# Expert weights and routing in small pieces inside the attention steps, with the last eight tiles routed between expert units

### Which function is being tuned?

```python
x = layernorm(x + conv_block(x))                       # x: 32 x 64 tokens, 128 wide
x = layernorm(x + cross_attention(x, ctx_1024, ...))   # 16 heads of 64, causal
x = layernorm(x + ffn(x))

def ffn(x):
    scores = sigmoid(x @ gate_w.T)                     # 32 experts
    sc = scores + e_bias
    group_scores = top_k(sc.reshape(T, 8, 4), 2)[0].sum(-1)
    # keep the best 4 of 8 groups, then the best 6 experts in them
    topk_w = take(scores, topk_idx); topk_w = topk_w / (topk_w.sum() + 1e-20) * 2.5
    h = relu(einsum("th,eih->tei", x, up_w)) ** 2 * combine[:, :, None]
    moe = einsum("tei,ehi->th", h, down_w)
    return moe + relu(x @ shared_up_w.T) ** 2 @ shared_down_w.T
```

### Which lines change?

The loops over attention steps and expert groups are unrolled. The weights come in ten groups, seven spread over steps 5 to 9, 14 and 15, three in the draining steps. Routing is three objects: tiles 0 to 3 in steps 8 to 11, tiles 4 to 7 in steps 12 to 15, and tiles 8 to 15 between units 14 to 34. Each is a generator that gives one or two dependent VectorE operations at a time. The sigmoid becomes an exponential on ScalarE, an addition on GpSimd and a reciprocal on VectorE. The first nine units are issued inside the three draining steps. For this the buffers and PSUM banks are laid out anew. The two VectorE products of a unit are as before, but for their buffers.

```diff
-        SHARE_UNITS = (3, 9, NC - 2)
-        H_BANKS, SHARE_BANKS, DOWN, FIN = (0, 1, 6), (2, 3, 7), 4, 5
+        DOWN, FIN = 6, 7
+        MARKS_LATE, LOGITS_LATE, ROUTE_LATE = (0, 9), (0, 12), (0, 13)
+        ROUTING_LATE = range(14, NC + 17)
+        DRAIN_UNITS = (0, 1, 2, 3, 5, 7, 9)
+        SHARE_UNITS = {2: (1, 16), 3: (1, 17)}
...
+        WEIGHT_GROUPS = ((0, 4), (4, 4), (8, 2), (10, 4), (14, 4), (18, 4), (22, 4), (26, 4), (30, 4), (34, 2))
+        WEIGHTS_AT = {5: (0,), 6: (1,), 7: (2,), 8: (3,), 9: (4,), 14: (5,), 15: (6,), 16: (7, 8), 17: (9,)}
...
+        def units_of(unit, n, half):
+
+            for c in range(DRAIN_UNITS[2 * (n - NT) + half], DRAIN_UNITS[2 * (n - NT) + half + 1]):
                 unit(0, c)
...
 +            def router(k):
+
+                w = routings[k]
+                val, grp, one = w.val, w.grp, w.one
+                dve.wait_ge(pool_plus1, k + 1)
+                nc.vector.reciprocal(w.val_ap[0], w.val_ap[2]).then_inc(dve_score, 1)
+                yield
...
+                yield from best_cut(w, TOPG, grp(3), G, grp(5), grp(6))
+                dve.wait_ge(pool_marks, 8 if k == 2 else 4)
+                yield from best(w, TOPG, G, grp(4), grp(5), grp(6), grp(7), grp(9))
...
+            def some_routing(n, count):
+
+                if 8 <= n < NT:
+                    for _ in range(count):
+                        next(routers[n // TPG - 2], None)
...
+            def unit(g, c):
+                if c < NRC:
+                    weighted(g, c)
+                inner(g, c)
+                if g * NC + c in ROUTING_LATE:
+                    next(routers[2], None)
...
+                n = q * ATT_SLOTS + s
                 if t.live and s % 2 == 0:
+                    some_routing(n, 1 + s // 2)
                     queries(1)
+                    some_routing(n, 1)
                     queries(3)
+                    some_routing(n, 1)
...
+                some_routing(n, 2 - s % 2)
                 if t1.live and s % 2:
                     sums()
                 if t3.live:
                     residual()
+                some_routing(n, 1)
                 if t3.live:
                     x2()
+                if n >= NT:
+                    units_of(unit, n, 0)
...
+                if n in (11, 15):
+                    some_routing(n, 30)
+                if n >= NT:
+                    units_of(unit, n, 1)
...
 # TensorE
+                def weights_turned(k):
...
+                    first, count = WEIGHT_GROUPS[k]
+                    for i in range(count):
+                        last = tr(bank(6)[:, i * P:(i + 1) * P], nat[:, first + i, :], ident)
+                    last.then_inc(pe_wffn, 1)
+
+                weights_of(n, 0, weights_turned)
+                if n >= NT:
+                    units_of(unit, n, 0)
...
-                    for k in range(s * WEIGHTS // LAGS, (s + 1) * WEIGHTS // LAGS):
-                        if k >= 3:
-                            pe.wait_ge(act_whi, 3 * (k - 2))
-                        for i in range(4):
-                            n = 4 * k + i
-                            nat = up_nat[:, n, :] if n < NC else down_nat[:, (n - NC) * P:(n - NC + 1) * P]
-                            last = tr(bank(k % 3)[:, i * P:(i + 1) * P], nat, ident)
-                        last.then_inc(pe_wffn, 1)
```

More of the change, by code:

```diff
@@ L192, in decoder @@
[L192 to L199, removed]
+        n_e, n_g = TPG * E, TPG * G
@@ new lines, in decoder, with __init__, val, grp @@
+        r_more = sb("r_more", [P, 2 * n_g + 8 * TPG])
+        u_room, wo_room = (a[:, :, :].rearrange("p j d -> p (j d)") for a in (u_sb[:, NT // 2:, :], wo_sb))
+        v_room, v_rest = (v[:, :, :].rearrange("p h d -> p (h d)") for v in v_sl)
+        class Routing:
+            def __init__(self, nt, val, grp, eight, one, c3):
+                self.nt, self.val_ap, self.grp_ap, self.one_ap = nt, val, grp, one
+                self.eight = eight.rearrange("p (t n) -> p t n", n=8)
+                self.c3 = c3.bitcast(BF16).rearrange("p (t k e) -> p t k e", t=nt, k=3)
+            def val(self, i, n=E):
+                return self.val_ap[i][:, 0:self.nt * n].rearrange("p (t e) -> p t e", e=n)
+            def grp(self, i):
+                return self.grp_ap[i].rearrange("p (t g) -> p t g", g=G)
+            def one(self, i, n=None):
+                ap = self.one_ap[:, i, :]
+                return ap.unsqueeze(2).broadcast_to([P, self.nt, n]) if n else ap
@@ new lines, in decoder @@
+        four = Routing(TPG, [u_room[:, i * n_e:(i + 1) * n_e] for i in range(8)],
+                       [late[:, 6 * D + i * n_g:6 * D + (i + 1) * n_g] for i in range(8)] + [r_more[:, i * n_g:(i + 1) * n_g] for i in range(2)],
+                       r_more[:, 2 * n_g:], r_1_sb[:, :, :], late[:, 0:3 * n_e // 2])
+        eight = Routing(2 * TPG, [a[:, i * 2 * n_e:(i + 1) * 2 * n_e] for a in (u_room, wo_room) for i in range(4)],
+                        [v_room[:, i * 2 * n_g:(i + 1) * 2 * n_g] for i in range(10)], v_rest[:, 0:16 * TPG],
+                        v_rest[:, 16 * TPG:24 * TPG].rearrange("p (i t) -> p i t", i=4), v_room[:, 20 * n_g:20 * n_g + 3 * n_e])
@@ L202, in sems @@
+        routings, first_tile = (four, four, eight), (0, TPG, 2 * TPG)
+        one_col = sb("one_col", [P, 1])
         def sems(names):
@@ L240, in four_heads, with att_steps @@
             return slice(8 * (k // 2) + k % 2, 8 * (k // 2) + 8, 2)
[L242 to L250, removed]
+        def att_steps(step):
+            for n in range(NT + LAGS):
+                step(n // ATT_SLOTS, n % ATT_SLOTS)
         class Tile:
@@ L265, in cols, with weights_of, routed_at, ffn_steps @@
                 return bass.ds(self.n(width), count or width)
-        def ffn_steps(eng, unit, tail):
-            for c in range(NC):
+        WEIGHT_GROUPS = ((0, 4), (4, 4), (8, 2), (10, 4), (14, 4), (18, 4), (22, 4), (26, 4), (30, 4), (34, 2))
+        WEIGHTS_AT = {5: (0,), 6: (1,), 7: (2,), 8: (3,), 9: (4,), 14: (5,), 15: (6,), 16: (7, 8), 17: (9,)}
+        def weights_of(n, part, do):
+            for k in WEIGHTS_AT.get(n, ())[part:part + 1]:
+                do(k)
+        def routed_at(n):
+            return {7: 0, 11: 1}.get(n)
+        def units_of(unit, n, half):
+            for c in range(DRAIN_UNITS[2 * (n - NT) + half], DRAIN_UNITS[2 * (n - NT) + half + 1]):
                 unit(0, c)
-            with eng.Fori(1, NG) as g:
-                for c in range(NC):
-                    unit(g, c)
+        def ffn_steps(unit, tail, behind=0):
+            for n in range(DRAIN_UNITS[-1] - behind, NG * NC):
+                unit(n // NC, n % NC)
             tail()
@@ new lines, in marks @@
+            def marks(w, k):
+                if k:
+                    pool.wait_ge(act_x2t, 2 * NT)
+                nc.gpsimd.memset(w.val_ap[7], 1.0).then_inc(pool_marks, 1)
+                nc.gpsimd.memset(w.grp_ap[9], 1.0).then_inc(pool_marks, 1)
+                pool.wait_ge(pool_marks, 4 * k + 2)
+                for mark in (w.val(7), w.grp(9)):
+                    nc.gpsimd.memset(mark[:, :, 0:1], 0.0).then_inc(pool_marks, 1)
+            def unit(g, c):
+                pool.wait_ge(act_inhi, g * NC + (c + 1))
+                if some(g * NC + (c + 1 - 3)):
+                    pool.wait_ge(pe_down, g * NC + (c + 1 - 3))
+                tt(in_lo[c % 3], inner_sl[c % IN_SLOTS], f32(in_hi[c % IN_SLOTS]), ALU.subtract).then_inc(pool_inlo, 1)
+                if (g, c) == MARKS_LATE:
+                    marks(eight, 1)
+                if (g, c) == ROUTE_LATE:
+                    scores(2)
+                if c == LAG + 5 and g:
+                    norm_rstd(g - 1)
@@ L407, in step @@
                     tt(m, m, over(st[:, 3, :], [P, H, S], 2), ALU.mult).then_inc(pool_norm, 1)
[L408 to L417, removed]
-                    for k in range(s * WEIGHTS // LAGS, (s + 1) * WEIGHTS // LAGS):
[L420 to L426, removed]
+                n = q * ATT_SLOTS + s
+                if n == 7:
+                    marks(four, 0)
+                weights_of(n, 0, weights_rest)
+                weights_of(n, 1, weights_rest)
                 if t.live:
@@ L435, in step @@
                     tt(x2t_lo[:, t3.cols(P)], x2t[:, t3.cols(P)], f32(x2t_hi[:, t3.cols(P)]), ALU.subtract).then_inc(pool_x2lo, 1)
-                if isinstance(q, int) and q == 0:
+                if q == 0:
                     x1_bias(s)
[L439 to L462, removed]
+                if n >= NT:
+                    for c in range(max(DRAIN_UNITS[2 * (n - NT)] - 3, 0), max(DRAIN_UNITS[2 * (n - NT) + 2] - 3, 0)):
+                        unit(0, c)
+            att_steps(step)
+            ffn_steps(unit, lambda: norm_rstd(NG - 1), 3)
         @block.scalar
@@ L584, in _, with route, weights_rounded @@
-            att_steps(act, step)
-            route(LATE_TILES, 2)
+            def route(k):
+                w = routings[k]
```

(206 more changed lines are left out.)

435 lines of the change are left out of this document (168 added, 267 removed).

### What did one profiled run look like?

How to read it: one execution, slowest core, us unless ns; L and a number is a source line. 1 busy time by engine, 2 the same in 40 slices (tenths; PEclk the granted TensorE clock), 3 DMA queues, 4 the chain that set the end, 5 groups by cost and what they waited for, 6 DMA issues and landing times.

```text
span 413.6 us, 9988 instructions
## 1 busy us (share of the span) xinstructions
PE 355.7 (86%) x3665; PEld 289.6 (70%) x3665; DVE 302.2 (73%) x621; ACT 216.3 (52%) x448; POOL 239.7 (58%) x265
## 2 busy tenths in 40 slices
PE   0499687999999999999999967577779999999991
PEld 0345576899989999998999957445456776776760
DVE  3869767567666767666766568789998898888861
ACT  3444556453543546353544375363537687686771
POOL 0499826363535355462535476634448797897891
PEclk9999898999999999999999968868989999999997
DMA  3991000000000000000000000000000000000000
GB/s 91 362 266 28 7 8 8 8 8 4 11 5 10 6 6 6 6 0 0 0 0 0 2 0 2 0 2 0 0 1 1 2 1 25 0 16 9 0 25 25
DMA packets 11835, 9.86 MB, mean 24 GB/s; under 512 B 1401, under 2 KB 10402, under 8 KB 11810
## 3 DMA queue, kind: packets, MB, share of 16 engines
q1 hardware_dynamic: 11810, 9.53, 8.1%
HBM read 8.48 MB, written 1.05 MB: 23 GB/s over the span
## 4 chain that ended last, share of the span: by engine, by line
PE 44%; DVE 24%; POOL 14%; issue 8%; ACT 6%; DMA 1%; SPq 1%; DVEq 0%; POOLq 0%; ACTq 0%
PE psum L1001 6%; PE psum L1002 5%; PE psum L1003 5%; POOL att_a L431 5%; POOL att_a L407 4%; PE psum L1152 4%; PE psum L1174 4%; PE psum L1244 3%; DVE att_a L948 3%; PE psum L1245 3%; PE psum L1246 3%; PE psum L1266 2%; ACT att_a L546 2%; DVE cst L865 2%; PE psum L1032 2%
## 5 line engine op out<-in xcount | busy, mean ns | idle before, releaser
L458 POOL TENSOR_TENSOR parts<-att_b,parts 128x512 fp32r<-128x512 f32 x72 | 92.0, 1291 | 38.1 <-ACT parts L620 30.1
L599 ACT ACTIVATE att_a<-psum 128x512 f32<-128x512 f32 x72 | 42.9, 599 | 35.1 <-PE psum L1003 34.3
L1001 PE MATMUL psum<-parts 128*128 (+2 forms) x160 | 52.4, 328 | 4.2 <-ACT att_d L527 3.1
L961 DVE SCALAR_TENSOR_TENSOR att_b<-psum,att_a 128x512 f32<-128x512 f32 x72 | 49.4, 691 | 4.0 <-ACT att_a L599 0.9
L948 DVE TENSOR_TENSOR att_a<-psum,att_a 128x512 f32<-128x512 f32 x64 | 44.0, 688 | 11.0 <-ACT att_a L599 7.1
L620 ACT ACTIVATE parts<-att_b 128x512 fp32r<-128x512 f32 x72 | 44.9, 625 | 11.1 <-DVE att_b L961 11.1
L1002 PE MATMUL psum<-parts 128*128 (+2 forms) x160 | 49.8, 311 | 0.0
L1003 PE MATMUL psum<-parts 128*128 (+2 forms) x160 | 49.7, 310 | 0.0
L431 POOL TENSOR_TENSOR att_a<-att_a,cst 128x1024 f32<-128x1024 f32 x16 | 30.5, 1904 | 32.0 <-DVE cst L911 32.0
L400 POOL TENSOR_TENSOR lnst<-lnst,eps 128x1 f32<-128x1 f32 x16 | 3.0, 189 | 72.2 <-DVE lnst L886 72.2
L1244 PE MATMUL psum<-parts 128*128 128x512 f32 x72 | 40.1, 556 | 1.5 <-POOL parts L458 0.8
(11 more groups left out here) (203 smaller groups left out, 843.3 us busy)
## 6 DMA issues: line engine op xcount, KB each, us to landing
x_sb<-x SPq DMA_DIRECT2D x4, 256.0 KB, 6.3
ctx<-ctx SPq DMA_DIRECT2D x16, 64.0 KB, 1.8
out<-att_d SPq DMA_DIRECT2D x4, 256.0 KB, 2.3
cst<-consts SPq DMA_DIRECT2D x1, 560.0 KB, 6.6
att_a<-L_xattn_Wq SPq DMA_DIRECT2D x1, 512.0 KB
att_a<-L_xattn_Wkv SPq DMA_DIRECT2D x1, 512.0 KB
att_c<-L_xattn_Wkv SPq DMA_DIRECT2D x1, 512.0 KB, 6.6
bv_b<-L_xattn_bkv SPq DMA_DIRECT2D x1, 512.0 KB, 8.0
```

Of the source, the lines that this page charges most:

```text
L458: tt(in_lo[c % 3], inner_sl[c % IN_SLOTS], f32(in_hi[c % IN_SLOTS]), ALU.subtract).then_inc(pool_inlo, 1)
L599: activation(relu_sl[c % 3], bank(H_BANKS[c % 3]), ACT.Relu).then_inc(act_relu, 1)
L961: stt(inner_sl[c % IN_SLOTS], bank(H_BANKS[c % 3]), 0.0, once, ALU.max, ALU.mult).then_inc(dve_inner, 1)
L1001: mm(out, w[0], v[0], start=True, stop=False)
```

### How long did it take before?

| | |
|---|---|
| median of 3 runs | 413.99 us (412.45 to 415.39) |
| the profiled execution's own time | 415.41 us |
| its span | 413.6 us |
| PE busy, granted clock over the span | 355.7 us (86%), 0.952 of 2.4 GHz |
| DVE, POOL, ACT busy | 302.2, 239.7, 216.3 us |

### What was expected?

TensorE was taken to bound attention and most expert units, VectorE the late routing between. Start of unit 9 at 270, five units 8, 21 units with routing 49, last 37 units 58, tail 14: 399 us, range 389 to 410.

### What happened to the run time?

The edit saved 0.63% of the run time.

The changed kernel takes 411.71 us, the median of 14 runs, against 414.15 us before (14 runs on the same chips): a ratio of 0.9937, 95% interval 0.9918 to 0.9956. It is faster by 0.6%, where 399 us were forecast. The profiled execution has a span of 409.5 us against 413.6 us.

A forecast was written before the change was run, and what follows sets the result against it.

The forecast's parts named there:

- The attention steps grow by some 9 us: Attention steps: transposes about 3 us, logits 1, routing about 5; last full step ends near 238 us instead of 229.
- The draining steps hold nine units and unit 9 starts near 270 us: Three draining steps after attention: they keep about 32 us but now hold nine units, so unit 9 starts near 270.
- Twenty-one units with the routing of eight tiles in 49 us: Expert units carrying the late routing: 29 us of products at 1.38 us each and about 20 us of routing.
- the sum itself: Whole kernel: 270 + 8 + 49 + 58 + 14 = 399 us.
- to the start of unit 9: Everything through attention and draining steps: unit 9 starts near 270 us.
- five units: Expert units following the start of unit 9, before the late routing: 1.58 us each, 8 us.
- 37 units and the tail: End of the kernel: the last 37 units need 58 us, the tail 14 us as before.
- the late routing of four tiles at about 18 us: Kernel before, 274.04 to 306.00 us: VectorE bounds; ten units need 13.8 us, so the routing cost about 18 us.
- The way to the other side: Attention steps and late routing: eight steps lose 3 us each, late routing costs 30; 428 us. Slower by over 1%: 0.06.

### Why was the prediction wrong?

**The main cause of the measured outcome.** The kernel became only 2.4 us faster (411.71 us against 414.15) because routing on VectorE was moved to places where TensorE waits for VectorE. Units of the expert part are counted from 0. Between the last full attention step and unit 9 the change gained 24.6 us. It lost 10.1 us in the attention steps, 6.3 of them to routing, and 10.7 us between units 9 and 37, where eight tiles are now routed. The cuts show the price of each routing. In the kernel before, VectorE's part of the routing of twelve tiles inside the draining steps cost only 4.1 us, though it is 20.4 us of VectorE work, since TensorE waited for ScalarE there. The routing of the last four tiles between units cost 12.2 us. In the changed kernel the routing of eight tiles inside the attention steps costs 10.2 us, and that of the last eight between units 15.2 us. If the parts add up, routing went from 16.3 to 25.4 us. That is 9 us dearer, and it takes back most of what the rest of the change brings, 2.4 + 9.1 = 11.5 us by the same sum. Of that, issuing nine units inside the draining steps is the greater part: with them put behind these steps alone, the kernel took 421.8 instead of 411.7 us.

**The attention steps grow by some 9 us: right in size, off in parts.** The forecast had the last full step end near 238 us; it ends at 239.01, 10.1 us later than before. It gave 4 us to transposes and logits and 5 us to routing pieces. With the routing cut to a reciprocal and a copy the step ends at 232.75 us, so routing takes 6.3 us, and about 3 us are left for the rest. The logits were counted as eight products and 1 us; for eight tiles they are 16 products and twice 1.08 us. The place of the cost was foreseen: TensorE waits for the evictions of the query products, 5.5 us in total from 135 to 240 us, against 1.1 us with the routing cut.

**The draining steps hold nine units and unit 9 starts near 270 us: nearly right.** It starts at 272.41 us, 33.4 us behind the last full step where 32 were forecast. What was missed is the join, the point at which TensorE needs the routing's result. The first instruction of the first draining step on TensorE is now a transposition of shares that needs the very last routing piece, so TensorE stood still for 3.73 us and then ran its products in 0.63 us instead of 0.39 for a while. The granted clock between 235 and 255 us is 0.83, against 1.00 from 95 to 235 us. The trace so agrees with the Trainium skill, "TensorE: Matmul & The Clock Gate", Part 1, by which the clock is gated by how busy TensorE has been. The kernel before is no better off there, with 0.82 from 235 to 255 us behind its own wait of 4.05 us.

**Twenty-one units with the routing of eight tiles in 49 us: close.** From unit 14's first product at 282.30 to unit 35's at 332.97 us it is 50.7 us, with TensorE's wait of 3.05 us for the last piece at its end. Read as a cost, the 20 us of routing in it were too many: with that routing left out the same units take 38.6 us, 12.1 less, and TensorE then waits for VectorE only once, for 2.6 us. Two things around the stretch were left out: 1.9 us for the logits of eight tiles, and the slower clock behind the wait, with which units 35 and 36 took 5.0 us.

**The step that failed: the sum itself.** It was built from absolute terms and then compared with the measured time of the kernel before, without putting that kernel through the same terms. With them the kernel before comes to 228.9 us (last full step) + 32.9 (draining) + 31.8 (ten units with the late routing) + 62 x 1.58 = 98.0 (the others) + 14 = 405.6 us. Its trace has 413.6 us. So 8 us of the forecast gain of 15 were time that the terms lack in both kernels or that only the kernel before spends. Nearly all of it is the start of the units, which was not in the list: in the kernel before 12.2 us pass from the first up product at 261.83 us to the late routing at 274.04, for three units that the list prices at 4.7 us. Behind the late routing the terms hold: 59 x 1.58 + 14 = 107.2 us, and the trace has 107.6.

In the changed kernel each term came out too small:

| term of the forecast | forecast, us | measured, us |
|---|---|---|
| to the start of unit 9 | 270 | 272.4 |
| five units | 8 | 9.9 |
| 21 units with the routing of eight tiles | 49 | 50.7 |
| 37 units and the tail | 72 | 76.5 |
| sum | 399 | 409.5 |

The last term missed most, by 4.5 us. Of that 1.8 us are units 35 and 36, and the others stand 1.61 us apart on TensorE (339.54 to 341.15 us) and not 1.58, with each group's output turned back to tokens besides. The five units hold the logits. The measured median lies another 2.2 us above the 409.5 us of the trace, which counts the span alone. The same terms for both kernels leave a gain of 6.6 us (405.6 - 399). The traces have 4.1 us. The difference of 2.5 us is smaller than the one wait of 3.73 us at the join, which no term holds.

**What was mis-sized in the kernel before.** The forecast put the cost of the late routing of four tiles at about 18 us, which is its VectorE work, and with it left out the kernel is 12.2 us faster. What taking the early routing out of the draining steps brings had no term of its own, and VectorE's part of it was nearly free there, 4.1 us for 20.4 us of work.

**The way to the other side** (each of eight steps loses 3 us, the late routing 30) did not come about, but the pieces of the attention steps can cost that much by their place. With those of the attention steps moved in groups of five into every other step the kernel took 423.7 us.

### What carries over to other kernels?

Before work is moved out of a stretch where it looks costly, find out whether anything waits for it there: 20.4 us of VectorE work held up the old stretch by 4.1 us, and 21.4 us of it cost 10.2 us in the busy steps that took it in. Splitting a batch of short dependent operations is not free: one chain for twelve tiles was 20.4 us of VectorE's time, and two chains of four tiles each were 21.4 us together, some 6.5 us of which are the holds by GpSimd of the next section. Put the kernel before through the same sum as the kernel after, and forecast the difference; what a list of terms lacks in both kernels then drops out.

### What did the runs show of the hardware?

A VectorE operation with both inputs in SBUF can be held by a GpSimd operation for as long as that one runs. In the kernel after, VectorE and then GpSimd around 163 us:

```profile
162.66 0.28 DVE L857 TENSOR_TENSOR cst<-cst 128x32 f32<-128x32 f32 x1
162.98 1.83 DVE L858 TENSOR_TENSOR cst<-cst 128x32 f32<-128x32 f32 x1
164.84 0.49 DVE L886 TENSOR_TENSOR u_sb<-u_sb,cst 128x128 f32<-128x128 f32 x1
```

```profile
162.86 1.90 POOL L519 TENSOR_TENSOR att_a<-att_a,cst 128x1024 f32<-128x1024 f32 x1
```

Two operations of the same shape take 0.28 and 1.83 us; the second starts just behind a GpSimd subtraction, and both end together, at 164.8 us. The products of a unit, which read one input from PSUM, stay at 0.69 us throughout. That is what "SBUF — State Buffer" of the Trainium skill says under "Who interferes with whom": a VectorE instruction with two SBUF inputs contends with a GpSimd one that reads SBUF, and one with at most one SBUF input does not, outside the modes that use two ports. A conversion of 128x128 with one SBUF input was held as well, for 1.81 us:

```profile
240.37 1.81 DVE L902 CAST cst<-u_sb 128x128 bf16<-128x128 f32 x1
```

```profile
240.15 1.95 POOL L519 TENSOR_TENSOR att_a<-att_a,cst 128x1024 f32<-128x1024 f32 x1
```

Another of its shape took 0.23 us at 242.69 us, behind the GpSimd operation. The same section names casts among the operations that may take both ports. In the two routings of the attention steps four operations are held so, for 1.83, 1.83, 1.90 and 1.81 us. At 0.2 us for their like that is an estimated 6.5 us of the 21.4 us of VectorE's time. How much of the kernel's time this contention costs and how much the number of operations was not separated by a run.
